# Moving a wait for normalisation statistics to the head of TensorE's slot in a fused window-attention and box-filter kernel

## The chip, the cores and the metric

The kernel runs on one core of a Trainium2 chip. The metric is the device time of that core in microseconds (us). One program does all 32 images; there is no second core, so there is nothing to balance. The core has TensorE (PE; its weight loads are listed apart as PEld), VectorE (DVE), ScalarE (ACT), GpSimd (POOL) and SyncE (SP), which here only issues DMAs. Each engine works through its own list of instructions in order, and the lists meet at semaphores.

## The reference, cut to what matters

The input x has 32 images of 56 x 56 positions and 96 channels. Two residual layers follow each other:

```python
def _gn(v, G=32, eps=1e-05):                  # group norm over an image, 3 channels a group
    g = v.reshape(B_, H_, W_, G, C_ // G)
    m = mean(g, (1, 2, 4)); s = var(g, (1, 2, 4))
    return ((g - m) / sqrt(s + eps)).reshape(v.shape)

# layer 0: shifted-window attention, windows of 7 x 7, 12 heads of 8 channels
xw  = windows(roll(x, -3, -3))                # (32*64, 49, 96)
qkv = xw @ qkv_w.T + qkv_b
attn = softmax((q * 8 ** -0.5) @ k.T + bias + mask)
out = roll(unwindow((attn @ v) @ proj_w.T + proj_b), 3, 3)

# layer 1: a ratio of box sums, 5 wide along the row, 20 wide along the channels
s = box(x, W, 5); num = box(s * s, C, 20)
d = box(box(x * x, W, 5), C, 20); denum = d * norm
ratio = nan_to_num(num / denum, nan=1.0)

x = x + attention(_gn(x)); x = x + ratio(_gn(x))
```

Each image needs two sets of group statistics: one of x ahead of the attention (norm 1), one of the attention's result ahead of the box filter (norm 2).

## The kernel before, in words

An image is cut into 8 units (rows of 8 windows) and a unit into 4 steps of two windows. The kernel is a software pipeline written out by hand: every engine runs one loop over slots `s`, one slot for each attention step, and in each slot it issues what a table of offsets assigns to it. `steps(j)`, `units(s, at)` and `images(s, at)` say whether step j, a unit or an image has work in slot s. A unit's work comes up every 4th slot, an image's every 32nd. Slots are named below by their number modulo 32, so that slot 14 is the 15th of every 32.

TensorE's slot is, in this order: `times_v(s - 3)` (line 487, 24 small matmuls of the softmax numerators with V into `pO`), `scores(s + 1)` (line 460, Q times K into `pS`), `values(U)` every 4th slot (line 442), `turn_scores(s - 1)` (line 472, transposes of the scores into `pP`), then the work of units, groups and images: `turn_x` (line 394, transposes of the incoming tokens into `bankA`), `deep_squares` (555), `project_o` (510), `norm_weights` (528), `wide_squares` (561), `deep_y` (572), `turn_x1` (581), `turn_o` (500), `qk` (400 to 402), `norm_mean` (516) and `norm_variance` (521).

The statistics of an image go back and forth between engines. DVE aggregates the mean and variance of each channel (888). In slot 12 (norm 1) or 8 (norm 2) TensorE averages the means over the groups into `bankA` (516) and ACT takes them out (682 to 686). In slot 13 or 9 TensorE does `norm_variance` (521), the last thing in its slot, again into `bankA`; ACT reads that with two activations in `norm_root`: line 693 and, last, line 695, the logarithm. They stand in ACT's slot behind `exponentials` (662, the softmax exponential of step s - 1) and `high_qk` (641 and 643, the high halves of Q and K). In slot 14 or 10 ACT does the rest of the root (`norm_scale`, 705 to 719). For norm 1, TensorE multiplies the weights by the scales into `bankA` in slot 16 (528), ACT keeps their high halves (726, 730) and DVE their low halves in `fold` (893, 894), early in its slot 17.

`bankA` is one PSUM bank that `turn_x`, `values`, `turn_o` and the normalisation share. So TensorE must not write it before ACT or DVE has read it. That is what `wait_for_statistics(s)` (line 536) is for: in slot 14 it waits until line 695 of norm 1 is done (`norm_act[0]`, five links), in slot 10 the same for norm 2, and in slot 18 until `fold` is done (`folded`). In each of these slots `turn_x` is the first that writes `bankA`. All other orders around it come from semaphores named after what is done: `p_made` counts exponentials, `biased` the scores that DVE has taken out of PSUM (820), `shifted` POOL's subtraction of the maximum (1050).

Of the kernel before, what the change touches and what calls it, by code (L numbers as in the profile page):

```python
# [53 lines left out]
NORM1 = dict(aggr=-21, mean=-20, dev=-20, var=-19, root=-19, scale=-18, weights=-16, high=-16, fold=-15)  # L54
NORM2 = dict(aggr=39, mean=40, dev=40, var=41, root=41, scale=42)
# [45 lines left out]
def units(s, at):  # L101

    k = s - at
    return [k // 4] if k % 4 == 0 and 0 <= k // 4 < ALL_UNITS else []


def images(s, at):
    k = s - at
    return [k // STEPS] if k % STEPS == 0 and 0 <= k // STEPS < IMAGES else []
# [16 lines left out]
def steps(j):  # L126
    return [j] if 0 <= j < ALL_STEPS else []


def build(nc, x, wT, bias_row, pT, pb_row, flipped, consts, out):  # L130
    ctx = ExitStack()
    with ctx:
# [249 lines left out]
        def _(pe):  # L382

            def turn_x(U):

                pe.wait_ge(loaded[U % LOADS], loads_before(U))
                k = U - X_AHEAD
                if k >= 0:
                    pe.wait_ge(v_kept, 2 * (k + 1))
                elif U:  # L390
                    pe.wait_ge(x_kept, U)
                for t in range(4):
                    at = 2 * SIDE * t
                    mm = pe.transpose(bankA[0:C, at:at + 2 * SIDE], tok_in[U % LOADS][:, t, :], roll[0:2 * SIDE, :])  # L394
                mm.then_inc(xT_made, 1)
# [27 lines left out]
            def values(U):  # L423

                m, u = divmod(U, UNITS)
                if u == 0:

                    pe.wait_ge(folded, 2 * m + 2)
                pe.wait_ge(xl_made, min(U + 2, ALL_UNITS) if u < UNITS - 1 else U + 1)
                if U >= 2:  # L430
                    pe.wait_ge(o_kept, U - 1)
                else:
                    pe.wait_ge(x_kept, U + X_AHEAD)
                for w in range(2):
                    for p in range(PAIRS):
                        at = TOK * u + L * (2 * p + w)
                        xh, xl = XH[:, at:at + L], XL[:, at:at + L]
                        col = (2 * p + w) * C // 2
                        for part, (lhs, rhs) in enumerate(((xh, WHV), (xh, WLV), (xl, WHV))):
                            for h in range(2):  # L440
                                wv = rhs[m % 2][:, :].rearrange("c (a h d) -> c a h d", h=2, d=D)
                                mm = pe.matmul(bankA[64 * h:64 * h + L, col:col + C // 2], lhs, wv[:, :, h, :],  # L442
                                               start=(part == 0), stop=(part == 2))
                mm.then_inc(v_made, 1)

            def scores(j):

                U, p = divmod(j, PAIRS)
                u = U % UNITS
                if j % (2 * PAIRS) == 0:  # L450
                    pe.wait_ge(staged, 16 * (3 * HG + HQ) * (U // 2 + 1))
                if j:

                    pe.wait_ge(biased, j)
                Q, E = QS[u // 2 % 2], KE[u // 2 % 2]
                for w in range(2):
                    at = TOK * (u % 2) + L * (2 * p + w)
                    for gq, h0, h1 in ((0, 0, 4), (1, 4, 6), (1, 6, 8), (2, 8, 12)):
                        bank, col = divmod(h0 * L, HALF)
                        mm = pe.matmul(pS[64 * w:64 * w + 64, bank, col:col + (h1 - h0) * L],  # L460
                                       Q[:, gq, at:at + 64], E[:, h0:h1, at:at + L], start=True, stop=True)
                mm.then_inc(scores_made, 1)

            def turn_scores(j):

                pe.wait_ge(shifted, j + 1)
                if j:

                    pe.wait_ge(p_made, j)
                for h in range(HP):  # L470
                    c, at = divmod(h, HP // 2)
                    mm = pe.transpose(pP[:, c, QN * at:QN * at + QN], T[j % 4][0:QN, 2 * h:2 * h + 2, :], pick)  # L472
                mm.then_inc(turned, 1)

            def times_v(j):

                U, p = divmod(j, PAIRS)
                pe.wait_ge(p_made, j + 1)
                if p == 0:
                    pe.wait_ge(v_kept, 2 * U + 2)  # L480
                    if U:

                        pe.wait_ge(o_made, U)
                for h in range(HP):
                    col = VC * (HP * p + h)
                    for w in range(2):
                        mm = pe.matmul(pO[64 * w:64 * w + L, col:col + VC], P32[j % 3][:, 2 * h + w, :],  # L487
                                       V[U % 2][:, 2 * p + w, h, :, :], start=True, stop=True)
                mm.then_inc(pv_made, 1)
# [46 lines left out]
            def wait_for_statistics(s):  # L536

                for m in images(s - 1, NORM1["var"]):
                    pe.wait_ge(norm_act[0], ACT_LINKS[0] * m + 5)
                for m in images(s - 1, NORM2["var"]):  # L540
                    pe.wait_ge(norm_act[1], ACT_LINKS[1] * m + 5)
                for m in images(s - 2, NORM1["weights"]):
                    pe.wait_ge(folded, 2 * m + 2)
# [41 lines left out]
            pe.wait_ge(consts_in, 16 * 5)  # L585
            pe.wait_ge(dve_fills, len(scores_operands) + 1)
            for s in range(FIRST_SLOT, END_SLOT + 1):
                for j in steps(s - 3):
                    times_v(j)
                for j in steps(s + 1):  # L590
                    scores(j)
                for U in units(s, V_AT):
                    values(U)
                for j in steps(s - 1):
                    turn_scores(j)
                wait_for_statistics(s)
                for U in units(s, FILL_AT):
                    turn_x(U)
                for G in groups(s, DEEP_AT):
                    deep_squares(G)  # L600
                for U in units(s, PROJ_AT):
                    project_o(U)
                for m in images(s, NORM1["weights"]):
                    norm_weights(m)
                for G in groups(s, WIDE_AT):
                    wide_squares(G)
                    deep_y(G)
                for G in groups(s, RATIO_AT):
                    turn_x1(G)
                for U in units(s, TURN_O_AT):  # L610
                    turn_o(U)
                for U in units(s, QK_AT):
                    qk(U)
                for which, at in enumerate((NORM1, NORM2)):
                    for m in images(s, at["mean"]):
                        norm_mean(m, which)
                    for m in images(s, at["var"]):
                        norm_variance(m, which)
# [3 lines left out]
        def _(act):  # L622
# [154 lines left out]
            for s in range(FIRST_SLOT, END_SLOT + 1):  # L777
                for G in groups(s, BOX_SQ_AT):
                    square_box(G)
                for U in units(s, V_AT):  # L780
                    keep_v(U)
                for G in groups(s, WIDE_AT):
                    invert(G)
                for U in units(s, TURN_O_AT):
                    keep_o(U)
                for j in steps(s - 1):
                    exponentials(j)
                for G in groups(s, Y_AT):
                    normalise(G)
                for U in units(s, FILL_AT):  # L790
                    keep_x(U)
                for G in groups(s, DEEP_AT):
                    keep_squares(G)
                for m in images(s, NORM1["high"]):
                    high_weights(m)
                for G in groups(s, SQ_AT):
                    square(G)
                for U in units(s, QK_AT):
                    high_qk(U)
                for which, at in enumerate((NORM1, NORM2)):  # L800
                    for m in images(s, at["dev"]):
                        norm_deviation(m, which)
                for which, at in enumerate((NORM1, NORM2)):
                    for m in images(s, at["root"]):
                        norm_root(m, which)
                for which, at in enumerate((NORM1, NORM2)):
                    for m in images(s, at["scale"]):
                        norm_scale(m, which)

# [295 lines left out]
```

## Time and profile before

| | before |
|---|---|
| median of 3 runs | 3242.18 us (3241.61 to 3242.74) |
| the profiled execution's own time | 3242.18 us |
| its span, first to last instruction | 3240.4 us |
| mean granted TensorE clock | 0.986 of 2.4 GHz |
| PE busy | 3157.0 us, 97% |
| PEld busy | 2668.2 us, 82% |
| DVE busy | 2883.8 us, 89% |
| ACT busy | 2282.5 us, 70% |
| POOL busy | 2267.1 us, 70% |

The profile is of one execution. Busy time is the union of an engine's instructions; a matmul's end is modelled and neighbouring matmuls overlap, so 97% says that hardly any time passes without a matmul under way and not that each runs at its best. The span is 1.8 us shorter than the time measured for the same execution. Slots follow each other every 2 to 4 us, and one image takes 97.7 us.

### The profile page before, as it was taken

The numbers are of one execution on the slowest core, as the hardware profiler recorded it, in microseconds if no ns is written. First come the engines' busy times: TensorE is split into PE (matmuls) and PEld (weight loads), VectorE is DVE, ScalarE is ACT, GpSimd is POOL, SyncE is SP. The second block draws the span as 40 slices with busy tenths as digits, with TensorE's granted clock in tenths as the row PEclk, the third lists the DMA queues.
The fourth block names the chain that finished last, engine by engine and source line by source line (L and its number), as shares of the span: only waits on it lengthen the run. The fifth ranks groups of instructions, "written<-read, shape, count | busy, mean of one in ns | idle before, by whom it ended". The sixth has DMA issues, their size and how long they took to land.

```text
span 3240.4 us, 146752 instructions
## 1 busy us (share of the span) xinstructions
PE 3157.0 (97%) x60544; PEld 2668.2 (82%) x60544; DVE 2883.8 (89%) x4882; ACT 2282.5 (70%) x4705; POOL 2267.1 (70%) x2522
## 2 busy tenths in 40 slices
PE   4999999999999999999999999999999999999997
PEld 3888888888888888888888888888888888888885
DVE  5999999999999999999999999999999999999983
ACT  2577777777777777777777777777777777777764
POOL 4677777777777777777777777777777777767763
PEclk8999999999999999999999999999999999999995
DMA  3333333333333333333333333333333333333320
GB/s 85 93 84 94 86 89 90 91 87 90 91 87 89 95 85 87 93 89 87 95 86 87 94 88 88 88 92 87 90 93 85 88 95 86 88 97 75 77 65 24
DMA packets 385696, 280.19 MB, mean 86 GB/s; under 512 B 261931, under 2 KB 384908, under 8 KB 385036
## 3 DMA queue, kind: packets, MB, share of 16 engines
q1 hardware_dynamic: 384652, 270.69, 33.9%
q8 instruction: 485, 7.95, 1.1%
q14 instruction: 175, 1.43, 0.1%
q10 hardware_dynamic: 384, 0.11, 0.0%
HBM read 39.35 MB, written 38.54 MB: 24 GB/s over the span
## 4 chain that ended last, share of the span: by engine, by line
PE 92%; ACT 3%; SPq 2%; issue 1%; DVE 1%; DMA 0%; ACTq 0%; POOL 0%; DVEq 0%; POOLq 0%
PE pP L472 22%; PE pO L487 19%; PE pS L460 9%; PE pM L555 6%; PE pM L572 5%; PE pM L510 5%; PE pM L442 5%; PE pM L561 5%; PE pM L394 3%; PE pM L500 3%; PE pM L400 3%; PE pM L401 3%; PE pM L402 3%; PE pM L581 2%; SPq L335 1%
## 5 line engine op out<-in xcount | busy, mean ns | idle before, releaser
L1050 POOL TENSOR_TENSOR T<-T,MX 128x588 f32<-128x588 f32 x1024 | 1212.3, 1185 | 889.8 <-DVE MX L827 886.8
L662 ACT ACTIVATE P<-pP 128x588 f32<-128x588 f32 x1024 | 673.7, 658 | 418.4 <-PE pP L472 411.9
L820 DVE TENSOR_TENSOR T<-pS,table 128x588 f32<-128x588 f32 x1024 | 783.5, 765 | 82.4 <-PE pS L460 53.8
L472 PE MATMUL pP<-K,T 113*128 113x113 f32 x6144 | 818.9, 269 | 0.8 <-ACT P L662 0.8
L827 DVE TENSOR_REDUCE MX<-T 128x12 f32<-128x588 f32 x1024 | 778.3, 760 | 25.9
L487 PEld LDWEIGHTS pO<-V,P 128*49 128x49 f32 x24576 | 646.2, 125 | 162.4 <-ACT P L662 69.2
L487 PE MATMUL pO<-V,P 128*49 128x18 f32 x24576 | 747.1, 200 | 0.4 <-DVE O L857 0.4
L472 PEld LDWEIGHTS pP<-K,T 113*128 113x128 f32 x6144 | 602.6, 141 | 93.3 <-issue 1.0
L460 PE MATMUL pS<-KE,QS 128*64 128x196 bf16 (+1 forms) x8192 | 466.4, 231 | 17.3 <-DMA KE<-KS 16.3
L767 ACT ACTIVATE rd<-pM,tiny 112x384 f32<-112x384 f32 x224 | 130.3, 582 | 362.1 <-PE pM L561 362.0
L460 PEld LDWEIGHTS pS<-KE,QS 128*64 128x64 bf16 x8192 | 309.8, 110 | 18.6 <-DMA KE<-KS 17.0
L652 ACT ACTIVATE V<-pM 49x384 f32<-49x384 f32 x512 | 262.9, 514 | 45.4 <-PE pM L442 39.1
L572 PEld LDWEIGHTS pM<-K,ybox 96*112 96x112 f32 x1792 | 217.9, 183 | 69.5 <-issue 5.9
L1027 POOL TENSOR_TENSOR ybox<-y,Y 96x448 f32<-96x448 f32 x224 | 254.6, 1137 | 17.6
L1015 POOL TENSOR_TENSOR y<-Y 96x472 f32<-96x472 f32 x224 | 217.5, 971 | 41.1 <-ACT Y L739 38.8
L1011 POOL TENSOR_TENSOR XL<-X,XH 96x392 bf16<-96x392 f32 x256 | 238.3, 931 | 0.0
L555 PE MATMUL pM<-K,SQ 96*112 96x96 f32 x1792 | 217.6, 266 | 3.0 <-DVE numt L913 1.9
L572 PE MATMUL pM<-K,ybox 96*112 96x96 f32 x1792 | 216.0, 265 | 0.0
L907 DVE SCALAR_TENSOR_TENSOR numt<-pM,rd 112x384 f32<-112x384 f32 x224 | 125.0, 558 | 100.5 <-PE pM L572 54.1
L510 PE MATMUL pM<-OT,PT 97*96 97x392 f32 x512 | 211.1, 493 | 1.9 <-DVE numt L913 1.9
L1020 POOL TENSOR_TENSOR y<-y 96x448 f32<-96x448 f32 x224 | 208.5, 931 | 0.7
L442 PE MATMUL pM<-WHV,XH 97*49 97x48 bf16 x4096 | 196.1, 184 | 12.6 <-ACT OT L671 12.6
(94 smaller groups left out, 5976.6 us busy)
## 6 DMA issues: line engine op xcount, KB each, us to landing
KE<-KS SPq DMA_DIRECT2D x512, 147.0 KB
KS<-knh SPq DMA_DIRECT2D x768, 49.0 KB
QS<-qnh SPq DMA_DIRECT2D x768, 49.0 KB
out<-tok_out SPq DMA_DIRECT2D x384, 84.0 KB
tok_in<-x SPq DMA_DIRECT2D x224, 84.0 KB
KS<-knl SPq DMA_DIRECT2D x384, 49.0 KB
QS<-qnl SPq DMA_DIRECT2D x384, 49.0 KB
tok_in<-x SPq DMA_DIRECT2D x224, 63.0 KB
```

Of the source, the lines that this page charges most:

```text
L442: mm = pe.matmul(bankA[64 * h:64 * h + L, col:col + C // 2], lhs, wv[:, :, h, :], start=(part == 0), stop=(part == 2))
L460: mm = pe.matmul(pS[64 * w:64 * w + 64, bank, col:col + (h1 - h0) * L], Q[:, gq, at:at + 64], E[:, h0:h1, at:at + L], start=True, stop=True)
L472: mm = pe.transpose(pP[:, c, QN * at:QN * at + QN], T[j % 4][0:QN, 2 * h:2 * h + 2, :], pick)
L487: mm = pe.matmul(pO[64 * w:64 * w + L, col:col + VC], P32[j % 3][:, 2 * h + w, :], V[U % 2][:, 2 * p + w, h, :, :], start=True, stop=True)
L510: pe.matmul(bankB[0:C, 0:TOK], PT[:, :], OT[:, :], start=True, stop=True).then_inc(proj_made, 1)
L555: mm = pe.matmul(bankB[0:ROWS2, C * t:C * t + C], SQ[:, ROWS2 * t:ROWS2 * t + ROWS2], band, start=True, stop=True)
L572: mm = pe.matmul(bankC[0:ROWS2, C * t:C * t + C], ybox2[:, ROWS2 * t:ROWS2 * t + ROWS2], band, start=True, stop=True)
L652: act.activation(V[U % 2][ps, :, :, h, 0:D], bankA[ps, 0:PAIRS * C].rearrange("p (w a d) -> p w a d", w=UNITS, d=D), ACT.Copy).then_inc(v_ ...
L662: act.activation(P32[j % 3][:, :, :].rearrange("p (c a w) q -> p c a (w q)", c=2, w=2), src, ACT.Exp).then_inc(p_made, 1)
L820: dve.tensor_tensor(T[j % 4][:, :, 0:L].rearrange("p (b h) k -> p b h k", b=2), pS[:, :, 0:HALF].rearrange("p b (h k) -> p b h k", k=L), t ...
L827: dve.tensor_reduce(MX[j % 4][:, :], T[j % 4][:, :, 0:L], AX.X, ALU.max).then_inc(maxed, 1)
L1050: pool.tensor_tensor(t, t, MX[j % 4][:, :].unsqueeze(2).broadcast_to([128, HEADS, L]), ALU.subtract).then_inc(shifted, 1)
```

## The change

There are two edits. On TensorE the call of `wait_for_statistics(s)` goes from behind `turn_scores` to the head of the slot, ahead of `times_v`. On ACT three loops over the two norms become one.

```diff
@@ TensorE's loop over slots
             for s in range(FIRST_SLOT, END_SLOT + 1):
+                wait_for_statistics(s)
                 for j in steps(s - 3):
                     times_v(j)
                 for j in steps(s + 1):
@@
                 for j in steps(s - 1):
                     turn_scores(j)
-                wait_for_statistics(s)
                 for U in units(s, FILL_AT):
                     turn_x(U)
@@ ScalarE's loop over slots
                 for which, at in enumerate((NORM1, NORM2)):
                     for m in images(s, at["dev"]):
                         norm_deviation(m, which)
-                for which, at in enumerate((NORM1, NORM2)):
                     for m in images(s, at["root"]):
                         norm_root(m, which)
-                for which, at in enumerate((NORM1, NORM2)):
                     for m in images(s, at["scale"]):
                         norm_scale(m, which)
```

A wait is attached to the instruction that follows it. These are TensorE's rows from the end of slot 13 to `turn_x` in slot 14, of norm 1 in one image. `norm1_act` is the semaphore that line 695 raises, `v_kept` and `loaded0` are about `bankA`'s last reader and the tokens' DMA. Before:

```order
L521 MATMUL pM<-g,K 96x1 [waits norm1_act]
L487 MATMUL pO<-V,P 49x18 [waits p_made]
L487 MATMUL pO<-V,P 49x18 x11
L460 MATMUL pS<-KE,QS 64x196 [waits biased]
L460 MATMUL pS<-KE,QS 64x98 x2
L460 MATMUL pS<-KE,QS 64x196 x2
L460 MATMUL pS<-KE,QS 64x98 x2
L460 MATMUL pS<-KE,QS 64x196
L472 MATMUL pP<-K,T 128x113 [waits p_made,shifted]
L472 MATMUL pP<-K,T 128x113 x5
L394 MATMUL pM<-K,tok_in 96x112 [waits v_kept,loaded0,norm1_act]
```

And with the change, the same place:

```order
L521 MATMUL pM<-g,K 96x1 [waits norm1_act]
L487 MATMUL pO<-V,P 49x18 [waits p_made,norm1_act]
L487 MATMUL pO<-V,P 49x18 x11
L460 MATMUL pS<-KE,QS 64x196 [waits biased]
L460 MATMUL pS<-KE,QS 64x98 x2
L460 MATMUL pS<-KE,QS 64x196 x2
L460 MATMUL pS<-KE,QS 64x98 x2
L460 MATMUL pS<-KE,QS 64x196
L472 MATMUL pP<-K,T 128x113 [waits p_made,shifted]
L472 MATMUL pP<-K,T 128x113 x5
L394 MATMUL pM<-K,tok_in 96x112 [waits v_kept,loaded0]
```

No matmul has moved; the wait has gone from the first `turn_x` transpose to the first matmul of `times_v`, which stands right behind line 521. Norm 2 in slot 10 reads the same with `norm2_act`. The third place is slot 18, where the wait is for `fold`; with the change its rows, from the last matmul of `qk` in slot 17 on, are:

```order
L402 MATMUL pM<-XH,WL 96x392
L487 MATMUL pO<-V,P 49x18 [waits p_made,folded]
L487 MATMUL pO<-V,P 49x18 x11
L460 MATMUL pS<-KE,QS 64x196 [waits biased]
L460 MATMUL pS<-KE,QS 64x98 x2
L460 MATMUL pS<-KE,QS 64x196 x2
L460 MATMUL pS<-KE,QS 64x98 x2
L460 MATMUL pS<-KE,QS 64x196
L472 MATMUL pP<-K,T 128x113 [waits p_made,shifted]
L472 MATMUL pP<-K,T 128x113 x5
L394 MATMUL pM<-K,tok_in 96x112 [waits v_kept,loaded1]
```

Here too only the name `folded` has moved, from the last of these rows to the second. Over the whole program each of the three kinds is moved to a `times_v` 31 times, 93 in all; the three of the first image's norm 1 and the last image's norm 2 fall into slots without `times_v`. The lists of ACT, DVE, POOL and SP are the same before and after, instruction by instruction.

## Rows read from the trace of the kernel before

**Rows 1.** The page's busy times, and its chain that ended last, by engine.
```profile
PE 3157.0 (97%) x60544; PEld 2668.2 (82%) x60544; DVE 2883.8 (89%) x4882; ACT 2282.5 (70%) x4705; POOL 2267.1 (70%) x2522
...
PE 92%; ACT 3%; SPq 2%; issue 1%; DVE 1%; DMA 0%; ACTq 0%; POOL 0%; DVEq 0%; POOLq 0%
```

**Rows 2.** Waits of PE, 63 to 3160 us: waiter <- releaser: us, times, longest.
```profile
PE pS L460 <- DMA KE<-KS: 16.3, 5, 13.8
PE pM L442 <- ACT OT L671: 12.6, 30, 0.4
...
PE pO L487 <- DVE O L857: 0.4, 2, 0.2
```

**Rows 3.** PE in time, slots 13 and 14: start us, us, line, count.
```profile
1645.98 0.25 PE L521 MATMUL pM<-g,K 96*96 96x1 f32 x2
1646.16 0.73 PE L487 MATMUL pO<-V,P 128*49 128x18 f32 x24
...
1647.12 0.80 PE L472 MATMUL pP<-K,T 113*128 113x113 f32 x6
1647.75 0.55 PE L394 MATMUL pM<-K,tok_in 112*96 112x112 f32 x4
...
1648.82 0.46 PE L460 MATMUL pS<-KE,QS 128*64 128x196 bf16 x8
```

**Rows 4.** ACT in time at the same place.
```profile
1645.23 0.66 ACT L662 ACTIVATE P<-pP 128x588 f32<-128x588 f32 x1 [0.40 <-PE pP L472]
1645.79 0.48 ACT L641 ACTIVATE qnh<-pM 96x392 bf16<-96x392 f32 x1
1646.18 0.49 ACT L643 ACTIVATE knh<-pM 96x392 bf16<-96x392 f32 x1
...
1646.85 0.26 ACT L695 ACTIVATE g<-pM,epsilon 96x1 f32<-96x1 f32 x1
```

**Rows 5.** The first and the last of 62 such places, PE and ACT.
```profile
98.25 0.73 PE L487 MATMUL pO<-V,P 128*49 128x18 f32 x24
98.94 0.26 ACT L695 ACTIVATE g<-pM,epsilon 96x1 f32<-96x1 f32 x1
...
3096.53 0.73 PE L487 MATMUL pO<-V,P 128*49 128x18 f32 x24
3097.22 0.26 ACT L695 ACTIVATE g<-pM,epsilon 96x1 f32<-96x1 f32 x1
```

**Rows 6.** PE released by ACT, two places in time; in brackets the idle before.
```profile
3177.00 0.26 ACT L695 ACTIVATE g<-pM,epsilon 96x1 f32<-96x1 f32 x1
3177.31 0.50 PE L555 MATMUL pM<-K,SQ 96*112 96x96 f32 x1 [0.70 <-ACT g L695]
...
1651.13 0.49 ACT L671 ACTIVATE OT<-pM 96x392 f32<-96x392 f32 x1
1651.77 0.21 PE L442 MATMUL pM<-WHV,XH 97*49 97x48 bf16 x2 [0.42 <-ACT OT L671]
```

**Rows 7.** The page's group of weight loads of `times_v`: busy, mean ns, idle.
```profile
L487 PEld LDWEIGHTS pO<-V,P 128*49 128x49 f32 x24576 | 646.2, 125 | 162.4 <-ACT P L662 69.2
```

**Rows 8.** End of `fold` on DVE, and PE's `times_v` in slot 18.
```profile
1655.90 0.25 DVE L894 TENSOR_TENSOR WLV<-pM,WHV 97x96 bf16<-97x96 f32 x1
...
1657.22 0.73 PE L487 MATMUL pO<-V,P 128*49 128x18 f32 x24
```

**Rows 9.** DVE in time, slot 14.
```profile
1646.94 0.46 DVE L850 RECIPROCAL rden<-pO 128x48 f32<-128x48 f32 x1
...
1647.90 0.76 DVE L820 TENSOR_TENSOR T<-pS,table 128x588 f32<-128x588 f32 x1
```

**Rows 10.** Stretches: us, busy PE PEld DVE ACT POOL, granted clock, DMA share, GB/s.
```profile
141.50:142.50 1.00, 0.03 (x2) 0.04 (x3) 0.92 (x2) 0.00 (x0) 0.47 (x1) 1.00 0.90 203
62.90:68.60 5.70, 4.75 (x80) 4.03 (x81) 4.83 (x7) 1.24 (x3) 2.78 (x3) 0.50 0.35 88
```

## The prediction

> **What bounds the kernel now.** I read the page's busy times and chain first [rows 1]: TensorE has a matmul under way in 97% of the span and carries 92% of the chain that ended last. VectorE comes next with 89%. Then I asked for TensorE's waits between 63 and 3160 us, the part in which attention steps run [rows 2]. The reader is to see how little there is: beside 16.3 us for a DMA near the start there are 12.6 us at line 442 in 30 pieces of 0.42 us, and next to nothing else. So a pause that is put into TensorE's stream has almost no wait behind it in which it could vanish; it goes into the time, unless a later slot gets shorter. The question is whether the moved wait makes a pause, and how long.
>
> **The wait for the root, 62 times.** The timeline of TensorE around slot 14 [rows 3] has line 521 at 1645.98, the last of slot 13, and `times_v` (487) right behind it at 1646.16. `turn_x` (394), the first that has to wait for ScalarE's line 695, stands at 1647.75. ScalarE's timeline of the same stretch [rows 4] has line 695 from 1646.85 to 1647.11 (1646.85 + 0.26). So before the change the wait at `turn_x` is over 1647.75 - 1647.11 = 0.64 us early and costs nothing; that is also why taking it away there can't gain anything. With the change `times_v` needs line 695 too, and it stands 1647.11 - 1646.16 = 0.95 us too early for that. ScalarE can't be sooner: line 695 is behind the exponential (662, to 1645.89), and lines 641 and 643 (to 1646.67), the last of which reads a `qk` result that TensorE finishes just ahead of line 521. All of it hangs on TensorE's own slot 13, so it doesn't move against TensorE.
>
> The distance is the same everywhere. At the first place it is 98.94 + 0.26 - 98.25 = 0.95, at the last 3097.22 + 0.26 - 3096.53 = 0.95 [rows 5]; there are 62 of them, 31 of norm 1 and 31 of norm 2, and all lie between 0.95 and 0.96. Line 695 runs 64 times. The other two (the first image's norm 1 and the last one's norm 2) have no `times_v` in their slot: TensorE waits there already, 0.70 us at 3177.31 [rows 6], and that stays.
>
> To the 0.95 comes what TensorE needs to get going again. The nearest row is the one where just this instruction, line 695, releases it: end at 3177.00 + 0.26 = 3177.26, matmul at 3177.31 [rows 6], which is 0.05 us. The other row ends at 1651.13 + 0.49 = 1651.62 and starts at 1651.77, 0.15 us. From above there is also the weight load of `times_v`, 125 ns [rows 7], if all of it is bared at the first matmul. It can't be less than nothing. I take 0.06, near the row with the same releaser: 1.01 us a place. The bounds are 0.95 and 0.95 + 0.05 + 0.125 = 1.13.
>
> The Trainium skill (TensorE: Matmul & The Clock Gate, Step-by-step: what each phase is for) says that TensorE loads the next tile's weights while the present matmul runs. By that a matmul held at a semaphore finds nothing running to hide its load behind; with the load's 125 ns a place the sum would be 3312 us, whereas the start 0.05 us behind its releaser leaves no room for most of it. I go by the row and keep the other as the upper end.
>
> **What the pause moves, and what is late next.** Queued behind the held matmul on TensorE are all of slot 14: `times_v`, `scores`, `turn_scores`. Who waits for these? VectorE's line 850 needs the end of `times_v`; it starts at 1646.94, 0.78 us behind `times_v`'s start, and then come 857 and 820, to 1647.90 + 0.76 = 1648.66 [rows 9]. TensorE's next `scores` (460) needs line 820 and starts at 1648.82 [rows 3], a margin of 0.16 us. That is small, but both ends hang on the same `times_v`, so both go back by 1.01 and the margin stays; VectorE idles once more and doesn't fall behind. ScalarE's next exponential waits for `turn_scores` and goes back with it. The exponential that the next slot's `times_v` (1648.23) reads is done since 1645.89. DMAs only get more time. So each pause is a plain delay of everything: 62 x 1.01 = 62.6 us.
>
> **The wait for `fold`, 31 times.** VectorE ends line 894 at 1655.90 + 0.25 = 1656.15, and slot 18's `times_v` starts at 1657.22 [rows 8]: 1.07 us to spare, and between 1.06 and 1.07 in every image from the third on (1.41 in the second). This third costs nothing. Its cover is TensorE's `qk` in slot 17; if that were gone, at most the difference would appear. A second semaphore on an instruction whose wait is already over I also cost at nothing: one is added at `times_v` and one taken off `turn_x`, 93 times each.
>
> **ScalarE's loops.** Norm 1 has its deviation, root and scale in slots 12, 13, 14 and norm 2 in 8, 9, 10. No slot has two of the three, so the merged loop issues the same list in the same order: nothing.
>
> **Sum.** The profiled execution took 3242.18 us, which is also the median of the runs. 3242.2 + 62.6 = 3304.8, rounded to 3305 us, 1.9% slower. With the bounds of a place: 3242.2 + 62 x 0.95 = 3301 to 3242.2 + 62 x 1.13 = 3312.
>
> **Rivals.**
>
> *Part of it comes back.* The 30 waits of 0.42 us at line 442 [rows 2] lie two slots behind slot 14. For it: they are TensorE's only regular waits, so they are where a pause could be repaid. Against it: they are released by ScalarE's line 671, which is at the end of an unbroken row of ScalarE work that starts with an exponential that TensorE itself releases in slot 14; that goes back too. If all came back: 3305 - 12.6 = 3292 us.
>
> *The pause is absorbed (not slower).* The profile's matmul ends are modelled, so TensorE could be waiting in places where the matmul row shows none. For it: the weight loads of `times_v` have 69.2 us of idle time put down to ScalarE's exponentials [rows 7]. If these were real waits, a pause of 1 us would let the exponentials get ahead and be won back in the slots that follow; it decides from the point where they hold 62 us in all, which they do, and the time would stay at 3242 us. Against it: the matmuls of the same line wait 0.4 us in all, and for another releaser [rows 2], and the exponential that `times_v` needs was done 1648.23 - 1645.89 = 2.3 us earlier [rows 3, 4]; a weight load without a rival simply has nothing to do there while long matmuls run.
>
> *The clock falls.* A pause of 1 us might take TensorE from 2.4 to 1.2 GHz. After the wait of 13.8 us near the start it worked at 1.2 GHz (granted 0.50) for 5.7 us more [rows 10], which costs up to 2.85 us. 62 of these are 177 us: 3482 us. Against it: between 141.50 and 142.50 TensorE has 0.03 us of matmuls, its neighbours are full, and the granted clock stays at 1.00 [rows 10]; the 30 waits of 0.42 us leave no mark either. The Trainium skill (TensorE: Matmul & The Clock Gate, A second HAM failure mode: psum-queue depth-cycling) tells of a kernel in which short idle moments between groups of matmuls were frequent enough for the clock to go back and forth. The trace has no such case in the body; two pauses in an image of 97.7 us are also rare.
>
> **How the numbers follow.** The plain delay has 0.84; its own range is 3301 to 3312. Part of it back, 3286 to 3300, has 0.06; absorbed 0.04; the clock or another follow-up delay above 3312 has 0.05; a gain from something I don't see 0.01. What a measurement of this kernel can tell from no change is about 0.2%, 6.5 us. Slower by more: 0.84 + 0.06 + 0.05 = 0.95; within it 0.04; faster 0.01. The range for 8 in 10 goes from 3298, as a few of the small waits may shrink, to 3312.
>
> **What would show it.** In the changed kernel's profile the waits of TensorE should have a new row: line 487 released by ScalarE's line 695, 62 times, 1.0 us at the longest, some 62 us in all, TensorE's busy share about 95%; in the timeline line 487 starts 0.05 to 0.1 us behind the end of 695, and 1.2 us behind line 521. Slot 18 should show no wait, the row at line 442 should still have 12 to 13 us, the granted clock in the body 1.00, and an image 99.7 us in place of 97.7. I am wrong if line 487 has pauses clearly shorter than 0.95 us (then ScalarE got there sooner), if the row is there but the time isn't (absorbed), or if other rows of TensorE's waits grow by more than a few us.

## The result and the profile after

The changed kernel takes 3302.73 us (median of 6 runs, 3301.46 to 3304.3) against 3241.89 us (6 runs). The ratio is 1.0185, 95% interval 1.0173 to 1.0199: 60.8 us slower, forecast 3305.

The page of the changed kernel, its busy times and its chain by engine, to be read against [rows 1]:

```profile
span 3300.8 us, 146844 instructions
PE 3160.9 (96%) x60544; PEld 2668.2 (81%) x60544; DVE 2882.9 (87%) x4882; ACT 2282.4 (69%) x4705; POOL 2268.7 (69%) x2522
...
PE 82%; ACT 6%; SPq 5%; DVE 3%; issue 3%; DMA 1%; ACTq 0%; POOL 0%; DVEq 0%; POOLq 0%
```

The span has grown by 60.4 us and the work of no engine has changed by more than 4 us. TensorE's part of the chain has gone down by ten points. Its waits say where the time went (waiter <- releaser: us, times, longest; the whole span):

```profile
PE pO L487 <- ACT g L695: 57.7, 62, 0.9
...
PE pS L460 <- DMA KE<-KS: 14.6, 2, 14.4
PE pM L442 <- ACT OT L671: 12.7, 30, 0.4
```

The first row is new. The second had 16.3 us in 5 pieces and the third is as it was [rows 2]. In the timeline of one of the 62 places, TensorE, then ScalarE, then VectorE (start, duration; in brackets the idle time before and its releaser):

```profile
1677.18 0.25 PE L521 MATMUL pM<-g,K 96*96 96x1 f32 x2
1678.37 0.73 PE L487 MATMUL pO<-V,P 128*49 128x18 f32 x24 [0.93 <-ACT g L695]
...
1681.02 0.46 PE L460 MATMUL pS<-KE,QS 128*64 128x196 bf16 x8
...
1678.06 0.26 ACT L695 ACTIVATE g<-pM,epsilon 96x1 f32<-96x1 f32 x1
1680.21 0.66 ACT L662 ACTIVATE P<-pP 128x588 f32<-128x588 f32 x1 [1.89 <-PE pP L472]
...
1679.14 0.46 DVE L848 RECIPROCAL rden<-pO 128x48 f32<-128x48 f32 x1 [1.07 <-PE pO L487]
...
1680.11 0.76 DVE L818 TENSOR_TENSOR T<-pS,table 128x588 f32<-128x588 f32 x1
```

`times_v` (487) starts 1678.37 - 1677.18 = 1.19 us behind line 521, where it was 0.18 [rows 3]: 1.01 us more. It starts 0.05 us behind line 695's end at 1678.32. The three engines go back together: VectorE (lines of it are 2 less than before) idles 1.07 us for `times_v`, and ScalarE idles 1.89 us for `turn_scores` where it idled 0.89. VectorE's line 818 ends at 1680.87 and the next `scores` stands at 1681.02, a margin of 0.15 us where before had 0.16 [rows 3, 9]. One stretch of 100 us in each kernel, the changed one first (us, busy PE PEld DVE ACT POOL, granted clock, DMA share, GB/s):

```profile
2000.00:2100.00 100.00, 97.72 (x1896) 82.83 (x1895) 89.78 (x154) 71.47 (x148) 70.70 (x79) 1.00 0.36 88
```

```profile
2000.00:2100.00 100.00, 99.58 (x1934) 84.82 (x1930) 91.73 (x157) 72.74 (x151) 72.61 (x81) 1.00 0.36 89
```

Two pauses fall on 100 us, TensorE's busy time is 1.86 us less, and all other engines do about 2% less work in the same time. The granted clock is 1.00 in both.

### The profile page after: what moved, and what is told of

Its sections match the earlier page's. It is cut to its first block, busy times and chain, and to the rows that moved or that the text cites. A ratio compares the mean times of both kernels' runs of the same rounds, so it can differ in the third digit from the quotient of the medians.

```text
span 3300.8 us, 146844 instructions
## 1 busy us (share of the span) xinstructions
PE 3160.9 (96%) x60544; PEld 2668.2 (81%) x60544; DVE 2882.9 (87%) x4882; ACT 2282.4 (69%) x4705; POOL 2268.7 (69%) x2522
## 4 chain that ended last, share of the span: by engine, by line
PE 82%; ACT 6%; SPq 5%; DVE 3%; issue 3%; DMA 1%; ACTq 0%; POOL 0%; DVEq 0%; POOLq 0%
PE pP L472 20%; PE pO L487 18%; PE pS L460 8%; PE pM L555 5%; PE pM L572 5%; PE pM L510 5%; PE pM L442 5%; PE pM L561 4%; SPq L327 4%; PE pM L394 2%; PE pM L500 2%; PE pM L581 2%; PE pM L400 2%; PE pM L401 2%; PE pM L402 2%
## 5 line engine op out<-in xcount | busy, mean ns | idle before, releaser
L487 PE MATMUL pO<-V,P 128*49 128x18 f32 x24576 | 747.1, 200 | 58.1 <-ACT g L695 57.7
L460 PE MATMUL pS<-KE,QS 128*64 128x196 bf16 (+1 forms) x8192 | 466.6, 231 | 15.6 <-DMA KE<-KS 14.6
L442 PE MATMUL pM<-WHV,XH 97*49 97x48 bf16 x4096 | 196.1, 184 | 12.7 <-ACT OT L671 12.7
```

## Experiments

The theory to be tested, D for distance: a wait costs TensorE the distance from the place where it stands to the end of what releases it, plus 0.05 us, and all of it goes into the time. The main rivals are that the position itself costs something (P), that `fold`'s wait or ScalarE's loops carry a part (F), and that the granted clock reacts to pauses (C, later L and N). Ratios and differences are against the kernel before in the same set of runs (medians of 3241.24 to 3242.20 us), unless another kernel is named.

### Which part of the change

**The root's waits alone at the head of the slot.** In this and the next kernels `wait_for_statistics` is split in two functions, one for the root and one for `fold`.

```diff
             for s in range(FIRST_SLOT, END_SLOT + 1):
+                wait_for_root(s, 0)
+                wait_for_root(s, 1)
                 for j in steps(s - 3):
                     times_v(j)
...
-                wait_for_statistics(s)
+                wait_for_fold(s)
```

> The kernel before, with the two waits for ScalarE's root (slots 10 and 14) at the head of TensorE's slot; the wait for fold and ScalarE's loops stay as they were. Theory D (distance): each of the 62 root waits costs its distance to line 695's end plus 0.05 us, and fold and the loops cost nothing, so all of the 61 us is here: 3300 to 3305 us, and line 487 released by line 695 62 times. Rival F: fold's wait or the merged loops carry a part; the time would be clearly under the changed kernel's 3302.7 us, at 3292 us if they carry a sixth.

Measured: 3304.76 us, ratio 1.0196 (1.0181 to 1.0211). TensorE's waits have the row of the changed kernel again (line 698 is line 695 of before):

```profile
PE pO L487 <- ACT g L698: 57.6, 62, 0.9
```

All of the slowdown is in these 62 waits.

**The complement: `fold`'s wait at the head, ScalarE's loops merged.**

```diff
             for s in range(FIRST_SLOT, END_SLOT + 1):
+                wait_for_fold(s)
                 for j in steps(s - 3):
...
-                wait_for_statistics(s)
+                wait_for_root(s, 0)
+                wait_for_root(s, 1)
...
-                for which, at in enumerate((NORM1, NORM2)):
                     for m in images(s, at["root"]):
                         norm_root(m, which)
-                for which, at in enumerate((NORM1, NORM2)):
                     for m in images(s, at["scale"]):
                         norm_scale(m, which)
```

> The complement: only fold's wait (slot 18) at the head of TensorE's slot, and ScalarE's three loops merged; the root's waits stay at turn_x. Theory D: fold is done 1.06 us before the slot begins, nothing is paid: 3241 to 3244 us. Rival P (position): a second semaphore ahead of the weight loads of times_v costs something by itself, whatever it waits for; with the 0.125 us of a weight load in 31 places 3246 us, and more if it costs more. Rival F: over 3250 us.

Measured: 3241.6 us, ratio 1.0002 (0.9993 to 1.0011). Nothing is paid; rival F is out. A second semaphore at the head of 31 `times_v` that is already raised doesn't show either.

**One of the two norms.** Only norm 2's root wait (slot 10) at the head, norm 1's and `fold`'s where they were.

```diff
             for s in range(FIRST_SLOT, END_SLOT + 1):
+                wait_for_root(s, 1)
                 for j in steps(s - 3):
...
-                wait_for_statistics(s)
+                wait_for_root(s, 0)
+                wait_for_fold(s)
```

> Only norm 2's root wait (slot 10) at the head of TensorE's slot, norm 1's and fold's at turn_x. Theory D: 31 pauses of 1.00 us and nothing else, 3241.9 + 31 = 3273 us, a few tenths less where DMA waits shrink: 3270 to 3274 us. Rival A (absorption between the two pauses of an image, 12.5 us apart): one pause alone would cost clearly more or less than half of the 61 us.

Measured: 3272.49 us, ratio 1.0094 (1.0081 to 1.0108), 31.3 us over before. Its row of waits has half of the changed kernel's:

```profile
PE pO L487 <- ACT g L698: 28.8, 31, 0.9
```

One pause of an image costs half of two; they don't repay each other.

### Distance or position

**The root's waits behind `times_v`, ahead of `scores`.** `fold`'s wait stays where it was.

```diff
                 for j in steps(s - 3):
                     times_v(j)
+                wait_for_root(s, 0)
+                wait_for_root(s, 1)
                 for j in steps(s + 1):
                     scores(j)
```

> The kernel before, with the root's waits one group further down than in the changed kernel: behind times_v and ahead of scores (line 460). Theory D: scores starts at 1646.73 in the trace of before and line 695 ends at 1647.11, so a pause is 0.38 + 0.05 = 0.43 us; 62 of them are 26.7 us, less up to 2 us of DMA waits that shrink: 3266 to 3269 us, all pauses equal. Rival P: a wait for another engine in the dense part of the slot costs about the same wherever it stands: near 3300 us.

Measured: 3268.48 us, ratio 1.0085 (1.0068 to 1.0102), 27.2 us over before.

**The root's waits behind `scores`, ahead of `turn_scores`.** The same two calls one group further down.

```diff
                 for j in steps(s + 1):
                     scores(j)
+                wait_for_root(s, 0)
+                wait_for_root(s, 1)
                 for U in units(s, V_AT):
                     values(U)
```

> The root's waits one more group down: behind scores and ahead of turn_scores (line 472). Theory D: line 472 starts at 1647.12 and line 695 ends at 1647.11, so a pause is 0.04 us with the 0.05 for the release; 2.5 us in all: 3242 to 3246 us. Rival P: clearly over 3250 us.

Measured: 3244.87 us, ratio 1.001 (1.0001 to 1.0020), 3.6 us over before. The rows of the two kernels, first the one behind `times_v`, then the one behind `scores`, where only the weight loads still show a wait:

```profile
PE pS L460 <- ACT g L698: 16.7, 62, 0.3
```

```profile
PEld pP L472 <- ACT g L698: 9.5, 62, 0.2
```

Three places in the slot give +63.5, +27.2 and +3.6 us for 62 waits, or 1.02, 0.44 and 0.06 us each. The distances in the trace of before were 0.95, 0.38 and -0.01 us; each plus 0.05 is 1.00, 0.43 and 0.04. Theory D holds, and P is out: the same wait costs 1.02 us or next to nothing, by its distance alone. The last of the three is no sharper than its interval, 0.3 to 6.5 us for all 62.

**ScalarE sooner.** The changed kernel, with the root's two activations ahead of `high_qk` in ScalarE's slot.

```diff
+                for which, at in enumerate((NORM1, NORM2)):
+                    for m in images(s, at["root"]):
+                        norm_root(m, which)
                 for U in units(s, QK_AT):
                     high_qk(U)
                 for which, at in enumerate((NORM1, NORM2)):
                     for m in images(s, at["dev"]):
                         norm_deviation(m, which)
-                    for m in images(s, at["root"]):
-                        norm_root(m, which)
```

> The changed kernel, with ScalarE's norm_root (693, 695) ahead of high_qk (641, 643) in its slot in place of behind it. Theory D: the pause is set by ScalarE's queue; line 693 can then start 0.1 us behind line 521 (1646.23 in the trace of before), line 695 ends near 1646.87, and the pause is 0.71 + 0.05 = 0.76 us: 62 of them are 47 us, 3287 to 3291 us if VectorE's line 833, which now gets its operand 1 us later, hides behind the pause; up to 0.2 us a place more if it doesn't, 3300 us. Rival P: the pause stays 1.0 us and the time at 3303 us.

Measured: 3283.78 us, ratio 1.013 (1.0114 to 1.0145), 42.5 us over before and 3.2 us under the range of theory D. From its timeline and its waits:

```profile
1667.44 0.25 PE L521 MATMUL pM<-g,K 96*96 96x1 f32 x2
1668.34 0.73 PE L487 MATMUL pO<-V,P 128*49 128x18 f32 x24 [0.64 <-ACT g L695]
...
1669.93 0.55 PE L394 MATMUL pM<-K,tok_in 112*96 112x112 f32 x4
1670.51 0.73 PE L487 MATMUL pO<-V,P 128*49 128x18 f32 x24
1671.18 0.46 PE L460 MATMUL pS<-KE,QS 128*64 128x196 bf16 x8
...
1668.03 0.26 ACT L695 ACTIVATE g<-pM,epsilon 96x1 f32<-96x1 f32 x1
...
1670.28 0.76 DVE L819 TENSOR_TENSOR T<-pS,table 128x588 f32<-128x588 f32 x1
```

```profile
PE pM L442 <- ACT OT L671: 5.4, 30, 0.2
```

`times_v` now starts 0.90 us behind line 521, so a pause is 0.90 - 0.18 = 0.72 us and not 0.76; 62 are 44.6 us. The direction is as D says: the pause is set by where ScalarE has line 695 in its queue. The sum missed because the pause was a little shorter and because the waits at line 442 shrank from 12.6 to 5.4 us, which I hadn't taken into it. That leaves 44.6 - 7.2 = 37.4 us of the 42.5 measured. Most of the other 5 us stand at two places behind norm 1's pause: the next `times_v` comes 1670.51 - 1669.93 = 0.58 us behind `turn_x` where it was 0.48, and its `scores` 1671.18 - 1670.51 = 0.67 us behind that where it was 0.59 (1647.75 and 1648.82 in [rows 3], `times_v` at 1648.23). That is 0.18 us a place and 5.6 us for 31. VectorE's line 819, which `scores` waits for, ends at 1671.04, 0.14 us ahead of it. So the condition in the expectation wasn't met: VectorE gets its operand later in this kernel and does not quite hide it.

### Can anything be won back at line 442?

**keep_o sooner.** The kernel before, no wait moved, with the last two activations of norm 1's scale behind the exponential of the next slot; they stood ahead of `keep_o` (671), which releases line 442.

```diff
-                else:
-                    norm_link(m, 0, 11, ... DG[0:C, C:C + 1] ...)
-                    norm_link(m, 0, 12, ... DG[0:C, 0:C] ...)
+            def norm_diagonal(m):
+                # the same two links
...
                     exponentials(j)
+                for m in images(s - 1, NORM1["scale"]):
+                    norm_diagonal(m)
```

> The kernel before, without any moved wait, but with norm 1's last two activations (717, 719 of before) behind the exponential of the next slot in place of ahead of keep_o (671). It tests the rival of the prediction in which the 30 waits of 0.42 us at line 442 come back. Theory D: line 671 then ends near 1650.94, TensorE reaches values at 1651.35 and needn't wait; 30 x 0.42 = 12.6 us are gained: 3228 to 3232 us, and the row of line 442 is gone from TensorE's waits. Rival: line 442 is next held by something else (bankA's other readers, the exponential), and the time stays over 3236 us.

Measured: 3244.75 us, ratio 1.001 (1.0001 to 1.0018). No gain; theory D's 12.6 us missed, and its rival holds. The wait at line 442 is gone, and a longer one has come at line 528, which waits for `bankA`'s reader `keep_v` (652):

```profile
PE pM L528 <- ACT V L652: 18.7, 30, 0.6
```

ScalarE's timeline of that kernel in slots 15 and 16:

```profile
1652.56 0.76 ACT L748 ACTIVATE SQ<-X,g 96x448 f32<-96x448 f32 x1
1653.23 1.04 ACT L652 ACTIVATE V<-pM 49x384 f32<-49x384 f32 x2
```

ScalarE works without a longer break from slot 14 to slot 16, and line 652 stands at the end of it, behind a square (748, line 746 of before) of 0.76 us whose result isn't needed soon.

**And the square later.** The same kernel, with the square one slot later.

```diff
-SQ_AT, DEEP_AT, ... = 47, 50, ...
+SQ_AT, DEEP_AT, ... = 48, 50, ...
```

> The kernel before, as in the run with keep_o sooner (717 and 719 behind the next slot's exponential), and with square (746) one slot later, so that in slots 15 and 16 ScalarE takes V out of bankA (652) ahead of it. In the run with keep_o sooner alone the wait at line 442 went and one of 0.63 us at line 528, for line 652, came. Theory S: ScalarE's unbroken work from slot 14 to slot 16 is what holds TensorE there, and with 0.75 us less of it ahead of 652 neither wait is left: 12.6 us gained, 3228 to 3232 us. Rival: the wait moves once more, to the exponential or to what reads the square (line 555); the time stays within 4 us of before.

Measured: 3227.01 us, ratio 0.9954 (0.9941 to 0.9966). This version beats both kernels: 15.2 us under before, 75.7 us under the changed one. Neither wait is left in its list, and line 652 comes right behind line 721:

```profile
1642.83 0.38 ACT L721 ACTIVATE DG<-K,g 96x96 f32<-96x96 f32 x1
1643.24 1.06 ACT L652 ACTIVATE V<-pM 49x384 f32<-49x384 f32 x2
...
1646.17 0.76 ACT L748 ACTIVATE SQ<-X,g 96x448 f32<-96x448 f32 x1
```

The gain is more than the 12.6 us of idle time that line 442 showed. TensorE from `times_v` of slot 16 to `times_v` of slot 17, before and then in this kernel:

```profile
1650.32 0.73 PE L487 MATMUL pO<-V,P 128*49 128x18 f32 x24
1650.89 0.46 PE L460 MATMUL pS<-KE,QS 128*64 128x196 bf16 x8
...
1654.54 0.73 PE L487 MATMUL pO<-V,P 128*49 128x18 f32 x24
...
1641.42 0.73 PE L487 MATMUL pO<-V,P 128*49 128x18 f32 x24
1641.99 0.46 PE L460 MATMUL pS<-KE,QS 128*64 128x196 bf16 x8
1642.25 0.21 PE L442 MATMUL pM<-WHV,XH 97*49 97x48 bf16 x2
...
1645.07 0.73 PE L487 MATMUL pO<-V,P 128*49 128x18 f32 x24
```

The slot took 4.22 us and takes 3.65 (4.30 with `keep_o` sooner alone), 0.57 us less in an image, so 30 images give some 17 us; against that stands one new wait of 3.6 us at line 555, for the square. At line 442 `values` now starts 0.26 us behind `scores`, 0.20 us ahead of the modelled end of `scores`, where before it started 0.88 us behind [rows 6]. The 0.42 us of idle time had been counted from that modelled end, so they were too little for what the wait cost. A kernel with the square later and `keep_o` where it was has not been run, so the gain belongs to the two moves together.

### A longer pause, and the clock

**`fold`'s wait one slot sooner.** The kernel before with one more wait, at the head of slot 17, where `fold` is still 1.61 us away (the 1 in the call is the number of slots behind `norm_weights`; the old wait has 2). It was meant as one more point for theory D, with VectorE as the releaser.

```diff
             for s in range(FIRST_SLOT, END_SLOT + 1):
+                wait_for_fold(s, 1)
                 for j in steps(s - 3):
                     times_v(j)
```

> The kernel before, with fold's wait added one slot sooner, at the head of slot 17 ahead of times_v; the old waits stay. Theory D holds for another releaser too, VectorE in place of ScalarE: in the trace of before slot 17's times_v starts at 1654.54 and line 894 ends at 1656.15, a distance of 1.61, with 0.05 for the release 1.66 us; 31 such pauses are 51.5 us: 3290 to 3295 us. Rival C (clock): a pause of 1.7 us is long enough to let the granted clock fall; then far over 3300 us, and 0.50 in the rows behind the pauses.

Measured: 3385.05 us (3369.24 to 3408.64), ratio 1.0447 (1.0409 to 1.0486). The forecast of theory D was missed by over 90 us. The waits and a table of stretches around one of the pauses:

```profile
PE pO L487 <- DVE WLV L898: 49.1, 31, 1.6
```

```profile
580.00:587.60 7.60, 7.18 (x150) 5.47 (x145) 7.19 (x12) 6.43 (x17) 6.81 (x8) 1.00 0.14 36
587.70:589.20 1.50, 0.00 (x0) 0.00 (x0) 0.52 (x2) 0.90 (x3) 1.42 (x3) 1.00 0.28 70
589.24:590.90 1.66, 1.66 (x39) 1.55 (x40) 0.59 (x1) 0.00 (x0) 0.00 (x0) 1.00 0.38 97
590.30:607.20 16.90, 16.90 (x195) 14.27 (x195) 9.92 (x17) 6.58 (x12) 6.91 (x7) 0.52 0.37 92
607.40:620.00 12.60, 12.60 (x239) 10.73 (x239) 10.35 (x18) 8.43 (x17) 9.18 (x10) 0.98 0.09 23
```

The pauses are as forecast, 31 of up to 1.6 us and 49.1 us in all. What wasn't in the sum is the clock: 1.7 us behind this pause TensorE falls from 2.4 to 1.2 GHz (granted 1.00, then about 0.5) and stays there for some 17 us, in which it does 195 matmuls; in the next 12.6 us it does 239. The profiled execution took 3369.24 us, 128.0 over before, with a granted clock of 0.962 over the span. Its waits are 49.1 us, which leaves 78.9. Behind 20 of the 31 pauses the clock stood at 0.50, for 163.8 us in all; at half the clock that costs at most 82 us. So this is rival C of this run, and the size fits: by the medians (143.8 us over before) the pauses are a third of the loss, the clock the rest. The Trainium skill (TensorE: Matmul & The Clock Gate, HAM oscillation — how this bites in real kernels) tells of a kernel whose waits between groups of matmuls, of 3 to 5 us, bring the clock down again and again. This trace agrees that waits do this repeatedly, but here 1.6 us were enough behind 20 pauses of 31.

Is it the length of the pause, or the pause of 0.42 us at line 442, which ends some 3 us ahead of this one? Two kernels ask.

**The long pause without its neighbour.** The faster kernel above, with the same wait at the head of slot 17.

```diff
             for s in range(FIRST_SLOT, END_SLOT + 1):
+                for m in images(s - 1, NORM1["weights"]):
+                    pe.wait_ge(folded, 2 * m + 2)
                 for j in steps(s - 3):
                     times_v(j)
```

> The same kernel with fold's wait at the head of slot 17, which makes the pause of 1.6 us 31 times but without the pause of 0.42 us two slots sooner. Theory L (length): the clock falls because 1.6 us in one piece is too long, with or without a neighbour: 3229 + 51 + some 75 us, around 3355 us, and granted clocks of 0.50 in the body. Theory N (neighbour): it fell because 0.42 and 1.6 us stood 3 us apart; alone the pause is a plain delay: 3278 to 3284 us, clock 0.986 over the span.

Measured: 3321.5 us (3306.68 to 3330.42) against 3227.01 us for the same kernel without that wait: 94.5 us for 31 pauses, of which 49.1 us are the waits. The clock falls here too, as after a pause that ends at 189.69:

```profile
180.00:189.50 9.50, 8.10 (x178) 6.43 (x176) 8.15 (x16) 8.15 (x22) 8.60 (x11) 1.00 0.35 82
189.70:191.40 1.70, 1.70 (x39) 1.59 (x40) 0.64 (x1) 0.18 (x1) 0.38 (x1) 1.00 0.33 80
191.60:208.00 16.40, 16.40 (x190) 13.85 (x189) 9.47 (x16) 6.09 (x12) 6.90 (x7) 0.50 0.35 85
```

A pause of 1.6 us is enough by itself, which is against N and its 3278 to 3284 us; L's 3355 us was too much by 33.5. In the profiled execution, 94.4 us over, the clock stood at 0.50 behind 10 of the 31 pauses, for 99.0 us in all, which costs at most 49.5 us; 94.4 - 49.1 = 45.3 are to be explained. The falls of the two profiled executions, counted by how long after the pause's end they came:

| the clock fell | and stayed low for | 0.42 us ahead | alone |
|---|---|---|---|
| 0.4 to 1.1 us behind the pause | 3.4 us | 7 | 1 |
| 1.0 to 1.7 us behind it | 6.8 us | 8 | 4 |
| 1.7 to 1.9 us behind it | 17.1 us | 5 | 2 |
| as the pause ended | 10.2 to 13.7 us | 0 | 3 |
| not at all | | 11 | 21 |

Does the neighbour make it worse? Over the span the clock is 0.962 with it and 0.971 without. But most falls look alike with it and without it, their number is what differs, and pauses of the same length in the same surroundings had a fall or none. In the kernel without the neighbour the clock fell behind each of the six pauses between 189 and 710 us, and then behind none of the nine between 800 and 1650 us:

```profile
800.00:1650.00 850.00, 835.65 (x16267) 709.36 (x16266) 770.88 (x1307) 616.70 (x1260) 606.11 (x672) 1.00 0.36 88
```

So something that changes from one pause to the next, such as its moment, decides at a single pause. The two kernels differ in that too, as an image without a fall takes 99.4 us in one and 98.8 in the other, and they differ in the order of ScalarE's work. That the neighbour has a part isn't shown.

**A short pause with its neighbour.** The kernel before with that wait in slot 17, but behind `times_v`.

```diff
                 for j in steps(s - 3):
                     times_v(j)
+                for m in images(s - 1, NORM1["weights"]):
+                    pe.wait_ge(folded, 2 * m + 2)
                 for j in steps(s + 1):
                     scores(j)
```

> The kernel before with fold's wait in slot 17 behind times_v in place of ahead of it: the distance is 1656.15 - 1655.11 = 1.04 us, with the release 1.09, about as long as the changed kernel's pauses, and the 0.42 us at line 442 is 3 us ahead. Theory D with theory L: a plain delay of 31 x 1.09 = 34 us, 3273 to 3277 us, clock 0.986. Theory N: the clock falls here too, and the time is over 3290 us.

Measured: 3276.83 us (3276.0 to 3282.82), ratio 1.0111 (1.0098 to 1.0125), granted clock 0.986. The waits:

```profile
PE pS L460 <- DVE WLV L896: 28.7, 31, 0.9
...
PE pM L442 <- ACT OT L673: 12.7, 30, 0.4
```

34.6 us for 31 pauses is 1.12 us each, a plain delay and no sign of the clock: with 0.42 us ahead of it, a pause of 1.1 us had no fall in 31. (Line 673 is `keep_o`, line 671 of before.) The releaser was VectorE, so the rule of distance isn't ScalarE's alone.

## Why the prediction was right, point by point

- **What bounds.** TensorE, with next to no waits in which a pause could vanish [rows 1, 2]. Shown: the pauses add up to the time in six kernels, with 31 or 62 of them, from 0.06 to 1.12 us each. In a seventh, with ScalarE sooner, two smaller terms come in beside them.
- **The length of a pause.** 0.95 us from the timeline plus 0.06, so 1.01. The changed kernel's timeline has 1.01. The 0.05 us between line 695's end and the matmul is that of [rows 6]. The weight load of 125 ns [rows 7] does not come on top; the upper bound of 1.13 us wasn't needed. By the overlap of loads and matmuls that the Trainium skill describes (TensorE: Matmul & The Clock Gate, Step-by-step: what each phase is for) I had worked out 3312 us; the trace doesn't bear this out as a cost at a pause.
- **Their number.** 62 in the waits of the changed kernel, none elsewhere. The wait for `fold` and ScalarE's loops cost nothing, shown by their kernel (ratio 1.0002).
- **The sum.** 62 x 1.01 = 62.6 us against 60.8 measured. The kernel with the root's waits alone has the same 62 pauses and took 63.5 us, so a difference of 1.8 us says nothing. The waits for the DMA into KE went from 16.3 us in 5 pieces to 14.6 in 2, but in the kernel with `keep_o` sooner, which has no moved wait, they were 14.2; this can't be put down to the change.
- **What goes back together.** VectorE idles 0.99 us more there (1.07 us, where before had 0.08 between lines 833 and 850), ScalarE 1.00 more (1.89 for 0.89), and the margin of `scores` stays, 0.15 us for 0.16.
- **Rival, part of it comes back.** It didn't: line 442 kept 12.7 us. Its price of 12.6 us was too low, as the kernel with `keep_o` and the square shows: without the waits there, and at line 528, slot 16 takes some 17 us less over the program. The reason given, an unbroken row of ScalarE work that TensorE itself releases, fits with ScalarE's 1.00 us of more idle time, and with the two kernels on `keep_o`: with 671 sooner the wait only moved to line 528, and it went when the square of 0.76 us no longer stood ahead of line 652.
- **Rival, absorbed.** It didn't happen. The 69.2 us put down to ScalarE at the weight loads of `times_v` [rows 7] were no waits that a pause could win back, or the time would have stayed. They are 59.9 us in the changed kernel, but also in the kernel with `fold`'s wait and the merged loops, whose time didn't change.
- **Rival, the clock.** It didn't fall in the changed kernel, as the stretch at 141.5 with a pause of 1.03 us had suggested [rows 10]. But this rival was nearer than the text made it: with pauses of 1.6 us in place of 1.0 it costs about as much as the waits themselves (45 us) or more (95 us).
- **What the profile was to show.** The new row of waits has 62 entries, the row at line 442 is unchanged, the clock is 1.00, and an image takes 99.7 us. Three small things are off. The new row's total is 57.7 us where I wrote some 62, and its longest is 0.9 where I wrote 1.0: the profile counts idle time from the modelled end of the last matmul (0.25 us behind its start, where `times_v` used to follow after 0.18), so the pause in start times is 0.07 us longer. TensorE's busy share is 96% and not about 95%.

## What to carry to other kernels

A wait in an in-order queue costs the distance from where it stands to the end of its releaser, and on the engine that bounds the kernel all of it counts; so put it at the first instruction that really needs it, not at the head of a block, however early the head looks. Both numbers stand in the timeline of the kernel before: 0.64 us of slack in the old place, 0.95 us missing in the new one. When a short wait is taken from the bounding engine, look at what its releaser still has to do: the wait moves to the end of that work unless something is taken out of it. Here moving `keep_o` alone gained nothing, and with a 0.76 us square that was in no hurry moved as well the two were worth 15.2 us.

## What was not expected

A pause of TensorE can cost more than itself. 62 pauses of 1.0 us and 31 of 1.1 us left the granted clock at 0.986 over the span, like before. 31 pauses of up to 1.6 us took it to 0.971 in one kernel and to 0.962 in another, and by the medians the time beyond the waits was 45 and 95 us. After such a pause TensorE worked at 1.2 GHz for as long as 17 us, though it was busy in all of them. Not every pause did this, 10 and 20 of 31 in the two traces, and the runs of these two kernels spread over 24 and 39 us, those of every other kernel over less than 9. What decides at a single pause stays open, and with it where between 1.1 and 1.6 us this begins.

The second surprise is in the trace of `keep_o` and the square: 0.42 us of idle time in the profile was worth 0.57 us of time.
